# Graph layer on eight cores: tiles 1 to 4 loaded, rounded and multiplied in halves

## The edit

The loads of tiles 1 to 4 become two each: x and x2 with the first 256 adjacency columns (2,048 bytes of each row), then the other 256 (1,024 bytes). ScalarE rounds all adjacency columns of these tiles, half by half, and GpSimd's part of them goes. VectorE subtracts half by half. TensorE multiplies these tiles in twelve matmuls of 256 columns, and the products of the near half come first. Tiles from 5 on stay as they were.

```diff
--- before.py
+++ after.py
@@ -31,6 +31,8 @@
 
 
     DEFER = 5
+    EARLY = 4
     SMALL_AT = 10
     EPS_AT, RES_AT, MEANS_AT = 20, 10, 13
     X0, A0, H2 = 0, 2 * D, 2 * D + HW
@@ -107,6 +109,9 @@
         x_lo_ready = sem("x_lo_ready")
         w_hi_ready = sem("w_hi_ready")
         w_lo_ready = sem("w_lo_ready")
+        early_landed = [sem(f"early_landed{t}") for t in range(1, EARLY + 1)]
+        early_hi_ready = sem("early_hi_ready")
+        early_lo_ready = sem("early_lo_ready")
         hi_ready = sem("hi_ready")
         lo_ready = sem("lo_ready")
         tile_used = sem("tile_used")
@@ -153,7 +158,11 @@
                 if RAW <= i < RAW + CT:
 
                     sp.wait_ge(x_own_taken, i - RAW + 1)
-                if i < FULL:
+                if 1 <= i <= EARLY:
+                    sp.dma_start(raw[:, i, 0:H2], full[i, :, 0:H2]).then_inc(raw_landed[i], 16)
+                    sp.dma_start(raw[:, i, H2:], full[i, :, H2:]).then_inc(early_landed[i - 1], 16)
+                elif i < FULL:
                     sp.dma_start(raw[:, i % RAW, :], full[i]).then_inc(raw_landed[i % RAW], 16)
                 else:
 
@@ -184,11 +193,11 @@
 
             for t in range(CT):
 
-                if t > 0:
+                if t > EARLY:
                     split_hi(t)
                 pool.wait_ge(raw_landed[t], 16)
                 nc.gpsimd.tensor_copy(x_own[:, t, :], raw[:, t, X0:X0 + D]).then_inc(x_own_taken, 1)
-            for i in range(CT, X_ON_DVE):
+            for i in range(EARLY + 1, X_ON_DVE):
                 split_hi(i)
 
             pool.wait_ge(small_landed, 16)
@@ -212,6 +221,12 @@
 
                     act.wait_ge(tile_used, i - SPLIT + 1)
                 r, s = i % RAW, slot(i)
+                if i <= EARLY:
+                    nc.scalar.activation(hi[:, s, A0:H2], raw[:, r, A0:H2], ACT.Copy).then_inc(early_hi_ready, 1)
+                    act.wait_ge(early_landed[i - 1], 16)
+                    nc.scalar.activation(hi[:, s, H2:], raw[:, r, H2:], ACT.Copy).then_inc(hi_ready, 1)
+                    return
                 if i >= X_ON_DVE:
                     nc.scalar.activation(hi[:, s, X0:A0], raw[:, r, X0:A0], ACT.Copy).then_inc(x_hi_ready, 1)
                 cols = slice(A0 if i >= X_ON_DVE else A0 + POOL_COLS, BLOCK)
@@ -307,9 +322,19 @@
                 nc.vector.tensor_tensor(lo[:, s, X0:A0], raw[:, r, X0:A0], hi[:, s, X0:A0].bitcast(F32),
                                         ALU.subtract).then_inc(x_lo_ready, 1)
 
+                if i <= EARLY:
+                    dve.wait_ge(early_hi_ready, i)
+                    nc.vector.tensor_tensor(lo[:, s, A0:H2], raw[:, r, A0:H2], hi[:, s, A0:H2].bitcast(F32),
+                                            ALU.subtract).then_inc(early_lo_ready, 1)
+                    dve.wait_ge(early_landed[i - 1], 16)
+                    dve.wait_ge(hi_ready, i)
+                    nc.vector.tensor_tensor(lo[:, s, H2:], raw[:, r, H2:], hi[:, s, H2:].bitcast(F32),
+                                            ALU.subtract).then_inc(lo_ready, 1)
+                    return
                 dve.wait_ge(hi_ready, i)
                 if i < X_ON_DVE:
-                    dve.wait_ge(first_cols_ready, i)
+                    dve.wait_ge(first_cols_ready, i - EARLY)
                 nc.vector.tensor_tensor(lo[:, s, A0:], raw[:, r, A0:], hi[:, s, A0:].bitcast(F32),
                                         ALU.subtract).then_inc(lo_ready, 1)
 
@@ -458,11 +483,34 @@
                 s, x = slot(t), slice(X0 + b * D, X0 + (b + 1) * D)
                 return nc.tensor.matmul(ps_ax[b][:], x_part[:, s, x], adj_part[:, s, A0:], start=False, stop=stop)
 
+            def early_products(t):
+                def pair(x_part, adj_part, cols):
+                    for b in range(2):
+                        last = nc.tensor.matmul(ps_ax[b][:, cols.start - A0:cols.stop - A0],
+                                                x_part[:, t, X0 + b * D:X0 + (b + 1) * D], adj_part[:, t, cols],
+                                                start=False, stop=False)
+                    return last
+                near, far = slice(A0, H2), slice(H2, BLOCK)
+                pe.wait_ge(first_x_hi_ready, t)
+                pe.wait_ge(early_hi_ready, t)
+                pair(hi, hi, near)
+                pe.wait_ge(x_lo_ready, t)
+                pair(lo, hi, near)
+                pe.wait_ge(hi_ready, t)
+                pair(hi, hi, far)
+                pair(lo, hi, far)
+                pe.wait_ge(early_lo_ready, t)
+                pair(hi, lo, near)
+                pe.wait_ge(lo_ready, t)
+                return pair(hi, lo, far)
             def tile_products(t, branches, stop=False):
 
                 if t < X_ON_DVE:
                     pe.wait_ge(first_x_hi_ready, t)
-                    pe.wait_ge(first_cols_ready, t)
+                    pe.wait_ge(first_cols_ready, t - EARLY)
                 pe.wait_ge(hi_ready, t)
                 for b in branches:
                     product(hi, hi, b, t)
@@ -526,7 +574,9 @@
                                         start=True, stop=False)
             last.then_inc(tile_used, 1)
 
-            for t in range(1, TILES - DEFER):
+            for t in range(1, EARLY + 1):
+                early_products(t).then_inc(tile_used, 1)
+            for t in range(EARLY + 1, TILES - DEFER):
                 tile_products(t, (0, 1)).then_inc(tile_used, 1)
             for t in range(TILES - DEFER, TILES):
                 last = tile_products(t, (0,), stop=t == TILES - 1)
```

## The computation

```python
def _cxin_conv(x, a, eps, W, b):
    ax = a @ x                       # a: 4096 x 4096, x: 4096 x 128, float32
    h = ax + (1.0 + eps[0]) * ax
    for i in range(3):
        h = jax.nn.relu(h @ W[i].T + b[i])
    return h
out1 = _cxin_conv(x,  adj, eps1, W1, b1)
out2 = _cxin_conv(x2, adj, eps2, W2, b2)
y = jnp.concatenate((out1, out2), axis=1) @ Wm.T + bm
return _layernorm(x + y, axis=-1)
```

## The kernel as it stood

| what | value |
|---|---|
| time, median of 3 executions | 64.56 us (64.33 to 64.67) |
| the profiled execution: its time, and its slowest core's span | 64.82 us, 63.0 us (cores 61.7 to 63.0) |
| TensorE matmul, busy | 56.7 us (90%) |
| VectorE, ScalarE, GpSimd, busy | 46.7, 35.6, 6.9 us |
| chain that ended last, by engine | TensorE 56%, DMA 20%, load issue 10%, VectorE 6% |
| loads of a whole tile | 31 of 384 KB, median 10.4 us from issue to landing |
| the load of the small parameters (544-byte rows), issued behind the first ten tiles | 68 KB, 10.6 us from issue to landing |
| packets | 5620, 13.49 MB |

### One profiled run, no edit

One profiled execution on the slowest core, in us unless ns is written; L12 is line 12 of the kernel. 1 busy time (PEld: TensorE's weight loads), 2 busy tenths in 40 slices (PEclk: granted clock), 3 DMA queues, 4 the chain that ended last, 5 costly groups with the idle time before them and its releaser, 6 DMA issues.

```text
span 63.0 us, 844 instructions; the slowest of 8 cores (61.7 to 63.0 us)
## 1 busy us (share of the span) xinstructions
PE 56.7 (90%) x255; PEld 43.4 (69%) x255; DVE 46.7 (74%) x117; ACT 35.6 (56%) x81; POOL 6.9 (11%) x17
## 2 busy tenths in 40 slices
PE   5999588899999998999999999999999999999600
PEld 1333354688788576888888888888888888998500
DVE  0000775999993799999997999599599669887750
ACT  5400332436751997499554995697580754961840
POOL 1010552515000080000032000000000000000000
PEclk9999999999999999999999999999999999999999
DMA  0997999999999999999999999997300000000013
GB/s 0 257 261 187 269 296 246 283 328 332 334 349 353 341 314 291 316 320 344 320 328 343 306 372 316 322 300 212 109 34 0 0 0 0 10 0 0 0 61 105
DMA packets 5620, 13.49 MB, mean 214 GB/s; under 512 B 624, under 2 KB 1520, under 8 KB 5616
## 3 DMA queue, kind: packets, MB, share of 16 engines
q1 hardware_dynamic: 5616, 13.44, 68.3%
HBM read 13.18 MB, written 0.26 MB: 213 GB/s over the span
## 4 chain that ended last, share of the span: by engine, by line
PE 56%; DMA 20%; SPq 10%; DVE 6%; ACT 2%; issue 1%
PE ps_ax L459 44%; DMA raw<-in_full 20%; SPq L157 9%; DVE lo L313 4%; PE ps_g L494 3%; PE ps_z L483 1%; PE ps_ax L494 1%; PE ps_z L485 1%; PE ps_z L484 1%; PE ps_ax L508 1%; SPq L146 1%; ACT hi L218 1%; DVE y_out L445 1%; ACT hi L216 1%; ACT y_out L291 1%
## 5 line engine op out<-in xcount | busy, mean ns | idle before, releaser
L218 ACT ACTIVATE hi<-raw 128x512 fp32r<-128x512 f32 (+1 forms) x31 | 18.5, 596 | 9.9 <-DMA raw<-in_full 9.9
L313 DVE TENSOR_TENSOR lo<-raw,hi 128x512 fp32r<-128x512 f32 x31 | 23.1, 745 | 0.5
L459 PE MATMUL ps_ax<-hi 128*128 128x512 f32 x62 | 20.3, 396 | 1.7 <-ACT hi L218 1.5
L459 PE MATMUL ps_ax<-lo,hi 128*128 128x512 f32 x62 | 20.1, 392 | 0.2 <-DVE lo L313 0.2
L459 PE MATMUL ps_ax<-hi,lo 128*128 128x512 f32 x62 | 19.9, 390 | 0.0
L307 DVE TENSOR_TENSOR lo<-raw,hi 128x256 fp32r<-128x256 f32 x31 | 13.0, 420 | 3.4 <-ACT hi L216 3.1
L459 PEld LDWEIGHTS ps_ax<-hi 128*128 128x128 f32 x62 | 11.3, 188 | 5.8 <-DVE hi L303 3.1
L216 ACT ACTIVATE hi<-raw 128x256 fp32r<-128x256 f32 x24 | 10.0, 418 | 8.5 <-DMA raw<-in_full 8.2
L459 PEld LDWEIGHTS ps_ax<-lo,hi 128*128 128x128 f32 x62 | 11.4, 188 | 3.2 <-DVE lo L313 0.8
L459 PEld LDWEIGHTS ps_ax<-hi,lo 128*128 128x128 f32 x62 | 11.6, 188 | 2.5
L303 DVE CAST hi<-raw 128x256 fp32r<-128x256 f32 x7 | 2.3, 330 | 6.9 <-DMA raw<-in_full 6.9
(11 more groups left out here) (66 smaller groups left out, 37.8 us busy)
## 6 DMA issues: line engine op xcount, KB each, us to landing
raw<-in_full SPq DMA_DIRECT2D x31, 384.0 KB, 10.4
par<-in_params SPq DMA_DIRECT2D x2, 192.0 KB, 9.4
raw<-in_first SPq DMA_DIRECT2D x1, 256.0 KB, 6.6
out<-y_out SPq DMA_DIRECT2D x2, 128.0 KB, 1.8
raw<-in_second SPq DMA_DIRECT2D x1, 128.0 KB, 9.7
par<-in_params SPq DMA_DIRECT2D x1, 128.0 KB, 9.2
par<-in_params SPq DMA_DIRECT2D x1, 68.0 KB, 10.6
```

What stands on the lines that cost most here:

```text
L218: nc.scalar.activation(hi[:, s, cols], raw[:, r, cols], ACT.Copy).then_inc(hi_ready, 1)
L313: nc.vector.tensor_tensor(lo[:, s, A0:], raw[:, r, A0:], hi[:, s, A0:].bitcast(F32), ALU.subtract).then_inc(lo_ready, 1)
L459: return nc.tensor.matmul(ps_ax[b][:], x_part[:, s, x], adj_part[:, s, A0:], start=False, stop=stop)
```

## Forecast, written ahead of the run

TensorE was taken as the bound, its matmuls nearly unbroken from 24.03 us to the end. An earlier start, with the added loads priced at almost nothing, was to save 0.0 to 0.3 us, likely 0.15: 64.4 us, range 64.0 to 65.1.

## Timing with the edit

The kernel now needs 0.71% more time.

| | before | after |
|---|---|---|
| time, median of 20 executions | 64.58 us | 65.15 us |
| ratio, 95% interval | | 1.0071, 1.0049 to 1.0093 |
| the profiled execution, its slowest core's span | 64.82 us, 63.0 us | 65.16 us, 63.4 us |
| TensorE matmul, busy | 56.7 us | 56.9 us |
| ScalarE, GpSimd, busy | 35.6, 6.9 us | 36.9, 6.7 us |

The kernel became 0.7% slower: 64.4 us was forecast, in a range of 64.0 to 65.1. The last three rows are worked out from the traces of all eight cores (a landing is the time at which the load's semaphore was full). The head of the kernel is earlier by 0.29 us, the landings behind it are later by 0.30 to 0.58 us, and the end is later by 0.31 us.

A forecast was written before the change was run, and what follows sets the result against it.

The forecast's parts named there:

- The matmul time stays: TensorE, split tiles: twelve 256-column products at about 0.12 us each, 1.44 us per tile against 1.37 us before.
- TensorE's stream starts earlier, by at most 0.3 us, because tile 5 still comes whole: Head: tile 3's 0.58 us wait shrinks, but tile 5 is rounded only by 13.81 us; TensorE reached it at 14.15 us before.
- From 16 us on a core's TensorE has no idle time, so such cores keep up to 0.3 us: Core 0: 0.19 us of idle TensorE between 12 and 16 us, none from 16 us; such cores gain up to 0.3 us.
- Four more issues and 512 short packets cost almost nothing: DMA queue: 512 shorter packets priced at almost nothing, from a 544-byte-row load at 348 GB/s; four issues of about 0.45 us.
- On the slowest core tile 10 takes the gain back: Slowest core: tile 10 lands at 20.25 us, ScalarE's 0.95 us follows, and TensorE starts it then regardless of the earlier gain.
- The strongest way to the other side: Loads from tile 5: extra packets cost 20 to 30 ns, landings 0.6 to 1.0 us later, about 65.1 us; slower: 0.25.

## Looking back

### Why the prediction was wrong

The main cause: the change makes eight loads of the four of tiles 1 to 4, so four more are issued ahead of tile 10, and these make the kernel slower. With only the two loads for each of these tiles, and everything else as before, the kernel took 64.99 us and 1.0084 (1.0052 to 1.0117) of the time of before. With only the halved rounding and products it took 1.0000 (0.9974 to 1.0025). Four loads of 8 KB that nobody reads, added to the kernel before behind tiles 1 to 4, gave 1.0109 (1.0028 to 1.019, four executions). The whole change gave 1.0071 (1.0049 to 1.0093).

**The matmul time stays.** Held. A tile of twelve products took 1.44 us where TensorE waited for nothing, as forecast, its busy time over the whole kernel went from 56.7 to 56.9 us, and the kernel with the halved work alone shows no cost.

**TensorE's stream starts earlier, by at most 0.3 us, because tile 5 still comes whole.** Held at its place. The products of tile 7 started at 16.72 us instead of 17.01 us, as the mean of the eight cores. One execution of each says this only roughly: two kernels whose first ten tiles are handled as before started tile 7 at 16.98 and 16.83 us, so the lead is 0.1 to 0.3 us. And the kernel with whole loads and halved work started tile 7 at 16.75 us and was no faster than before, so a lead of that size in the head is not yet a gain in the time that this measurement resolves.

**From 16 us on a core's TensorE has no idle time, so such cores keep up to 0.3 us.** This step failed. It took the idle time of the kernel before for a property of the later tiles, and did not ask how much room they had. Before, tile 10 landed at 19.11 us as the mean of the cores. The two ScalarE calls behind it on the slowest core of before end 0.94 us after they start, so the rounded tile is there at about 20.1 us (an estimate from these two), and TensorE came for it at 21.13 us: about 1 us of room. The head start of 0.3 us and landings that are later by 0.42 us at tile 10 and 0.58 us at tile 11 use most of that as a mean, and all of it on cores that land later than the mean. Core by core the same reckoning gives 0.07 us of room on one core and 0.96 to 1.45 us on the seven others before, and 0.07 or 0.08 us on three cores and 0.3 to 1.3 us on five after. Between 17 and 26 us one core of eight waited before and six of eight after. From the start of tile 7 to that of tile 13 the cores took 8.77 us after and 8.28 us before, 0.49 us more, which is more than the 0.29 us that the head had gained.

**Four more issues and 512 short packets cost almost nothing.** This is the term that was mis-sized: priced at about zero, it measures 0.5% to 1.3% over the kernels that have four more loads, 0.84% in the form of the change. The prediction took from a load of 544-byte rows, during which the queue still moved 348 GB/s, that short packets are cheap. The four more issues it named and put at nothing without a reason. The traces' packet records agree on the packets: the median is 46 ns for 1,024 bytes, 84 ns for 2,048 and 121 ns for 3,072, so a split row costs 46 + 84 - 121 = 9 ns more, and 512 of them on 16 engines at most 512 x 9 / 16 = 288 ns. The Trainium skill, "DMA: Bandwidth & Descriptors", section "Why small descriptors are slow (HBM only)", speaks of a fixed overhead for each packet; the 9 ns agree in kind. But a split by rows, with as many data packets as before and all of 3,072 bytes, was slower still, 1.0128 (1.0063 to 1.0193), with tile 10 landing 1.12 us later. Short packets are thus not needed for the loss. In the changed kernel they all belong to tiles 1 to 4, and tiles 5 to 8 landed no later (tile 8 at 16.59 us against 16.60 us); a share of them in the loss, up to the 288 ns, is not ruled out. The packets that signal a landing are too few: four more loads bring 64 of 9 ns, 36 ns for each of 16 engines. What all the slow-landing kernels share is the number of loads issued ahead of tile 10: in the four traces with 11 such loads tile 10 landed at 18.87 to 19.11 us, in the six with 15 at 19.38 to 20.23 us, with no overlap.

**On the slowest core tile 10 takes the gain back.** Right for that one core and too narrow: waits at tiles 10 and 11 became the usual thing, on other cores, once the loads were added and the head was earlier.

**The strongest way to the other side**, named as extra packets of 20 to 30 ns each and 65.1 us, came to the measured time, but by luck: packets cost 9 ns, and the tiles that land later are 9 and those behind, while tile 5 lands no later (12.98 us against 13.22 us).

**What the later landings meet.** At tiles 10 and 11 a GpSimd addition of 1.3 us stretches a VectorE subtraction from 0.42 to 1.4 us, and TensorE's waits often end there. It looked like the cause. Taken out of both kernels, with the bias left out of the result, it left the changed kernel at 1.0048 and the kernel before at 0.9977, a quotient of 1.0071 as with it. That speaks against it, but weakly: the quotient's interval is about 1.002 to 1.012 (an estimate from the two), and in the traces the stretch from tile 7 to tile 13 shrank by 0.44 us without the addition in the changed kernel and by 0.09 us in the kernel before. How much of the loss passes through the addition is not shown. Moving it ten tiles back, in both kernels, gave 1.0138 and 1.0047, and VectorE's statistics moved with it to the end, where TensorE then waited; that pair says nothing on the question.

**The way to the loss is not one.** The waits at tiles 10 and 11 were seen on six cores of eight in the changed kernel and with the loads split by rows, and on three with the four small loads issued behind tile 9. With the small loads behind tiles 1 to 4 no core waited there; tile 5 landed 0.59 us later, and TensorE was 0.37 us late at tile 7 already. With the two loads alone one core waited, for 0.10 us, and its trace does not show where its 0.8% arise. So that added loads cost time is shown; that the changed kernel loses it at tiles 10 and 11 is read from its one trace.

**What stays open.** Why does a load that carries 8 KB put off the landings behind it? Moved behind tile 9 the four small loads cost 1.0050 (1.0026 to 1.0074): tile 9 landed as before (17.44 us against 17.49 us) and tile 10 0.36 us later, so it isn't only that the issues of tiles 3 to 9 are put off. Nor is it a tile's own late issue: in the changed kernel the loads of tiles 13 and 14 were issued 0.5 and 0.6 us earlier than before and landed 0.54 and 0.80 us later. In the kernels with split loads the bytes moved by 16 us are as before (3,860 to 3,936 KB, against 3,895 to 3,946 KB in those with whole tiles and no added load), and fall behind from then to 20 us (5,084 to 5,203 KB against 5,269 to 5,337 KB) while the DMA engines stay about as busy (0.98 to 1.01 of the time from 16 to 22 us, against 1.01 to 1.02). The packets of 3,072 bytes take longer there, a mean of 147 to 155 ns from 16 to 22 us against 140 to 143 ns. In the kernels with small loads the packets do not slow down like this (143 to 144 ns), and the landings are late all the same. No run took this apart. The clock is not it: the mean granted clock was 0.9963 in the executions of the changed kernel and 0.9957 in those of the kernel before that were measured beside the kernel with the two loads alone.

### What to carry to other kernels

In a kernel like this one, fed by one queue, a load more among the first can have a price of its own, apart from its bytes and packets: find it by adding an almost empty load to the kernel before, at the place in question. When a stage ahead becomes faster, read from the trace how much room the later tiles have between landing plus rounding and use, core by core; idle time of zero doesn't say that there is room. The slowest core decides, and the room differs from core to core: here a mean room of about 1 us, a head start of 0.3 us and landings later by 0.4 to 0.6 us went with waits on six of eight cores. And when a suspect is taken out and the quotient stays, look at its interval before calling the suspect innocent.

### What the runs showed of the hardware

- Four loads of 16 rows of 512 bytes, in a queue that moves 13.4 MB, made the kernel slower by 0.5% (issued together behind tile 9) to 1.1% (one behind each of tiles 1 to 4, with an interval of 0.3% to 1.9%), and the loads behind them landed 0.3 to 0.6 us later.
- A load over 64 partitions took 0.52 to 0.60 us to issue. One over 128 partitions with rows of 3,072, 2,048 or 1,024 bytes took 0.42 to 0.43 us among the first, 0.43 to 1.05 us (median of the cores) for tiles 6 to 11, and 0.33 us from tile 14 on.
- The DMA engines' busy share doesn't tell the rate: on core 0 from 16 to 22 us it was 1.03 at 347 GB/s in the kernel before and 0.98 at 303 GB/s with the loads split by rows.
- A TensorE that had stood idle for 1.91 us was granted a clock of 0.5 (1.2 of 2.4 GHz) for 3.4 us soon after it had started again, on one core of one execution; it started tile 10 at 22.29 us, where the mean of the kernel before was 21.13 us.
